# Wk in two column blocks, and M0 computed and evacuated block by block around the first transposes

### Which function is being tuned?

```python
h = relu(layernorm(x))                      # x: 16 graphs x 512 nodes x 256
q = h @ Wq.T + bq;  k = h @ Wk.T + bk;  v = h @ Wv.T + bv
w = adj * exp(q @ k.T)
x = x + (w / w.sum(axis=2)) @ v             # layer 0
h = relu(layernorm(x))
q1, k1 = split(h @ Wqk);  v1 = h @ Wv1
s = mask * sum(q1 * (adj @ (k1 * mask)), -1) / sqrt(256)
out = x + softmax(s)[:, :, None] * v1       # layer 1
```

### Which lines change?

Wk's columns are reordered on the host so that its two column blocks are contiguous in each partition, and it is loaded in two transfers of 128 KB (rows of 1 KB) with a semaphore each. TensorE waits for Wq alone, then does the score bias, then M0's block 0, the transposes, and M0's block 1. ScalarE casts M0's block 0 ahead of the two hTh and block 1 behind them; VectorE makes the low parts of both blocks ahead of the two hTl. The projection takes M0's blocks with a wait for each. One warm-up product of 19 is left out.

```diff
-    WARM_UPS = 19
+    WARM_UPS = 18
-        wk_rows = wk_sb[:].rearrange("p (k d) -> p k d", k=KD)
+        wk_blocks = wk_sb[:].rearrange("p (k q c) -> p k q c", k=KD, q=KD)
...
-            sp.dma_start(wq_sb[:], wq_cols).then_inc(w0_landed, DMA)
+            sp.dma_start(wq_sb[:], wq_cols).then_inc(wq_landed, DMA)
...
+            def M0_high(k):
+                act.wait_ge(m0_psum, k + 1)
+                nc.scalar.activation(M0h[:, k], ps[:, BANK_M0 + k, 0:D], ACT.Identity).then_inc(m0h_ready, 1)
...
-            nc.scalar.dma_start(wk_sb[:], wk).then_inc(w0_landed, DMA)
+            for k in range(KD):
+                cols = slice(k * D, (k + 1) * D)
+                nc.scalar.dma_start(wk_sb[:, cols], wk[:, cols]).then_inc(wk_landed[k], DMA)
 
             normalise1(first, TILES1[3])
-            act.wait_ge(m0_psum, 1)
-            nc.scalar.activation(M0h[:], ps[:, BANK_M0:BANK_M0 + KD, 0:D], ACT.Identity).then_inc(m0h_ready, 1)
+            M0_high(0)
             hT_high(first, 0)
             hT_high(first, 1)
+            M0_high(1)
...
+            def M0_low(k):
+                dve.wait_ge(m0h_ready, k + 1)
+                nc.vector.tensor_tensor(M0l[:, k], ps[:, BANK_M0 + k, 0:D], f32(M0h[:, k]), ALU.subtract
+                                        ).then_inc(m0_ready, 1)
...
-            dve.wait_ge(m0h_ready, 1)
-            nc.vector.tensor_tensor(M0l[:], ps[:, BANK_M0:BANK_M0 + KD, 0:D], f32(M0h[:]), ALU.subtract
-                                    ).then_inc(m0_ready, 1)
+            M0_low(0)
+            M0_low(1)
             hT_low(first, 0)
             hT_low(first, 1)
-            dve.wait_ge(w0_landed, 2 * DMA)
+            dve.wait_ge(wq_landed, DMA)
...
-            dve.wait_ge(m0_psum, 1)
+            dve.wait_ge(m0_psum, KD)
...
-                pe.wait_ge(high_sem, n.count(KD, 1))
-                for k in range(KD):
-                    high(k, 0)
-                pe.wait_ge(high_sem, n.count(KD, 2))
-                for k in range(KD):
-                    high(k, 1)
+                for q in range(KD):
+                    if weight_sem is not None:
+                        pe.wait_ge(weight_sem, q + 1)
+                    pe.wait_ge(high_sem, n.count(KD, q + 1))
+                    for k in range(KD):
+                        high(k, q)
...
-            pe.wait_ge(w0_landed, 2 * DMA)
-            for k in range(KD):
-                mm = accumulate(ps[:, BANK_M0 + k, 0:D + 1],
-                                [(wk_rows[:, q, k * P:(k + 1) * P], wq_bq[:, q]) for q in range(KD)])
-            mm.then_inc(m0_psum, 1)
-            pe.wait_ge(const_ready, 3)
-            transpose_first_h()
...
+            def joint_weight(k):
+                pe.wait_ge(wk_landed[k], DMA)
+                accumulate(ps[:, BANK_M0 + k, 0:D + 1], [(wk_blocks[:, k, q], wq_bq[:, q]) for q in range(KD)]
+                           ).then_inc(m0_psum, 1)
+
+            pe.wait_ge(wq_landed, DMA)
+            score_bias()
+            joint_weight(0)
+            pe.wait_ge(const_ready, 3)
+            transpose_first_h()
+            joint_weight(1)
...
-            score_bias()
-            pe.wait_ge(m0_ready, 1)
-            project_s(first)
+            project_s(first, m0_ready)
```

More of the change, by code:

```diff
@@ L132, in graph_layers_kernel @@
         mask_landed = [sem(f"mask_landed{i}") for i in range(B)]
-        w0_landed, wqk_landed = sem("w0_landed"), sem("wqk_landed")
+        wq_landed, wk_landed, wqk_landed = sem("wq_landed"), [sem(f"wk_landed{k}") for k in range(KD)], sem("wqk_landed")
         wv_landed, wv1_landed, bv_landed = sem("wv_landed"), sem("wv1_landed"), sem("bv_landed")
@@ L668, in transpose_h2, with project @@
                 transposed(xn2, h2T_psum)
-            def project(n, weight, h, bank, high_sem, low_sem, done):
+            def project(n, weight, h, bank, high_sem, low_sem, done, weight_sem=None):
                 (wh, wl), (hh, hl) = weight, h
@@ L800, in score_bias, with project_s @@
                 mm.then_inc(bias_psum, 1)
-            def project_s(n):
-                project(n, (M0h, M0l), hT[n.number], BANK_SPROJ[n.number], hTh_ready, hTl_ready, sT_psum)
+            def joint_weight(k):
[8 more added lines that the diff above has]
+            joint_weight(1)
+            def project_s(n, weight_sem=None):
+                project(n, (M0h, M0l), hT[n.number], BANK_SPROJ[n.number], hTh_ready, hTl_ready, sT_psum, weight_sem)
             def project_s2(n):
                 project(n, (M1h, M1l), h2T[n.number], BANK_S2PROJ[n.number], h2Th_ready, h2Tl_ready, s2T_psum)
-            score_bias()
-            pe.wait_ge(m0_ready, 1)
-            project_s(first)
+            project_s(first, m0_ready)
             pe.wait_ge(bqbk_ready, 2)
@@ L895 @@
     shared = {
-        "wk": np.reshape(by_partition(L0_gnn_Wk_w), (P, -1)), "wvT": np.transpose(L0_gnn_Wv_w), "bv": L0_gnn_Wv_b,
+        "wk": np.reshape(np.swapaxes(np.reshape(by_partition(L0_gnn_Wk_w), (P, 2, 2, P)), 1, 2), (P, -1)), "wvT": np.transpose(L0_gnn_Wv_w), "bv": L0_gnn_Wv_b,
         "wqkT": np.transpose(L1_gnn_Wqk), "wv1": L1_gnn_Wv,
```

### What did one profiled run look like?

The page is one execution under the profiler, slowest core; times in us unless marked ns, Lnnn a source line. Parts: engine busy times, 40 slices in busy tenths (PEclk is TensorE's granted clock), DMA queues, the critical chain, the costliest instruction groups (busy, mean ns, idle before and its releaser), DMA issues.

```text
span 78.6 us, 1227 instructions; the slowest of 8 cores (77.8 to 78.6 us)
## 1 busy us (share of the span) xinstructions
PE 72.5 (92%) x444; PEld 64.5 (82%) x444; DVE 54.6 (70%) x154; ACT 32.2 (41%) x61; POOL 23.7 (30%) x27
## 2 busy tenths in 40 slices
PE   4995599999999999999999999999999999999920
PEld 4994498897787899999978789998889868899910
DVE  0098119979799926998886998788898460953540
ACT  0600346379997809001569875000055070315200
POOL 4025000050994000000589999200700000307300
PEclk9999999999999999999999999999999999999999
DMA  0989997898899999720000000000000000000573
GB/s 7 271 143 198 257 264 132 131 343 225 224 265 302 308 196 204 263 96 0 0 0 0 4 0 0 0 0 0 0 0 8 0 0 0 0 0 14 193 256 71
DMA packets 6101, 8.59 MB, mean 109 GB/s; under 512 B 336, under 2 KB 3536, under 8 KB 6096
## 3 DMA queue, kind: packets, MB, share of 16 engines
q1 hardware_dynamic: 5680, 8.00, 39.0%
q10 hardware_dynamic: 416, 0.52, 2.3%
HBM read 7.48 MB, written 1.05 MB: 109 GB/s over the span
## 4 chain that ended last, share of the span: by engine, by line
PE 84%; DMA 9%; POOL 1%; ACT 1%; issue 1%; DVE 1%; POOLq 0%
PE ps L638 78%; DMA wk_sb<-wk 9%; PE ps L645 3%; PE ps L656 1%; ACT s2Th L303 1%; DVE x L628 1%; POOL ident L240 0%; PE ps L778 0%; PE ps L770 0%; POOL ones L236 0%; PE ps L774 0%; POOL ident L237 0%; PE ps L813 0%; POOLq L240 0%; POOL neg_half L238 0%
## 5 line engine op out<-in xcount | busy, mean ns | idle before, releaser
L213 POOL TENSOR_TENSOR rstd<-ve,neg_half 128x4 f32<-128x4 f32 x3 | 3.5, 1175 | 27.5 <-DVE ve L404 27.5
L229 POOL TENSOR_TENSOR adj_in<-adj_in,mask_all 128x512 f32<-128x512 f32 x8 | 10.0, 1287 | 1.1 <-DVE xn L424 1.1
L638 PE MATMUL ps<-vh,Ph 128*128 128x258 f32 x32 | 8.1, 285 | 0.0
L638 PE MATMUL ps<-vl,Ph 128*128 128x256 f32 x32 | 8.0, 282 | 0.0
L234 POOL TENSOR_TENSOR x<-sv,x 128x256 f32<-128x256 f32 x4 | 2.9, 733 | 14.1 <-ACT sv L317 14.0
L783 PE MATMUL ps<-ones 128*128 128x128 f32 x38 | 6.1, 335 | 1.0 <-POOL ones L236 1.0
L783 PEld LDWEIGHTS ps<-ones 128*128 128x128 f32 x38 | 5.9, 248 | 1.0 <-POOL ones L236 1.0
L460 DVE TENSOR_TENSOR ps<-ps,adjT_in 128x512 f32<-128x512 f32 x8 | 5.6, 696 | 1.6 <-ACT ps L291 1.6
L638 PE MATMUL ps<-hTh,sTh 128*128 128x512 f32 x16 | 6.6, 412 | 0.0
L638 PE MATMUL ps<-hTl,sTh 128*128 128x512 f32 x16 | 6.3, 395 | 0.0
L638 PE MATMUL ps<-hTh,sTl 128*128 128x512 f32 x16 | 6.3, 395 | 0.0
(11 more groups left out here) (140 smaller groups left out, 200.2 us busy)
## 6 DMA issues: line engine op xcount, KB each, us to landing
adjT_in<-adjT SPq DMA_DIRECT2D x2, 1024.0 KB, 15.7
adj_in<-adj SPq DMA_DIRECT2D x2, 1024.0 KB, 17.6
x_in<-x SPq DMA_DIRECT2D x1, 512.0 KB, 7.6
wqkT_sb<-wqkT SPq DMA_DIRECT2D x1, 512.0 KB, 8.8
mask_all<-nodemask SPq DMA_DIRECT2D x2, 256.0 KB, 17.2
out<-x SPq DMA_DIRECT2D x2, 256.0 KB, 2.9
out<-x SPq DMA_DIRECT2D x4, 128.0 KB, 2.3
wq_sb<-wq_cols SPq DMA_DIRECT2D x1, 262.0 KB, 5.1
```

The source lines that it names most:

```text
L213: nc.gpsimd.tensor_tensor(rstd[:], ve[:], neg_half[:], ALU.pow).then_inc(rstd_sem, 1)
L229: nc.gpsimd.tensor_tensor(adj_t, adj_t, mask_all[n.number][:], ALU.mult).then_inc(adjm_ready, 1)
L638: mm = nc.tensor.matmul(out_ap, stationary, moving, start=begins and i == 0, stop=ends and i == len(pairs) - 1)
```

### How long did it take before?

| what | us |
|---|---|
| median of 3 runs | 80.85 |
| the profiled execution | 80.6 |
| its span, slowest core (core 3) | 78.6 |
| spans of the 8 cores | 77.8 to 78.6 |
| TensorE busy | 72.5 (92%) |
| VectorE busy | 54.6 (70%) |
| ScalarE busy | 32.2 (41%) |
| GpSimd busy | 23.7 (30%) |

### What happened to the run time?

Change in run time: +1.3%.

The changed kernel took 82.08 us, the median of 4 runs (81.83 to 82.95), against 81.04 us (80.8 to 81.36) for the kernel before in 4 runs. The ratio is 1.013, with a 95% interval of 1.0087 to 1.0173: slower by about 1.0 us, where 80.2 us had been predicted, and outside the range of 79.6 to 80.9. Every ratio here leaves out executions in which one die runs over 1% longer than the other at a lower clock, and those over 1.5% above the fastest of the same kernel.

The account below looks back on a forecast made before the run. The prediction took the start to be bound by Wk's landing, then by VectorE. With hTl ending 0.7 us sooner, 80.85 - 0.7 gives 80.15, taken as 80.2 us for blocks landing a little late; range 79.6 to 80.9.

Parts of the forecast that it names:

- that Wq lands at 6.8 us, and the score bias is done at 7.7: Start of the kernel: Wq lands at 6.8 us (1.67 plus 5.1), and TensorE does the score bias until 7.7.
- the forecast 12.75: End of the two hTl on VectorE: about 12.75 us instead of 13.47, 0.7 us sooner.
- The idle time in front of M0, 1.69 us: TensorE before M0: idles 1.69 us until Wk is in, about 8.7 us; the score bias waits only for Wq.
- The split of M0: M0 around the transposes: first half until 8.7 us, transposes until about 9.6 instead of 11.62, second half until 10.6.
- VectorE is the gate in front of the scores: Between hTl and the scores: VectorE works from 13.47 to 18.45 us with 0.46 idle; scores start at 18.51.
- TensorE's surplus: TensorE at the projection: gains about 1.3 us, more than VectorE's 0.7, and the surplus becomes idle time before the scores.
- the shift was kept: From the scores to the end: TensorE hardly idles, so what hTl gains, 0.7 us, is kept.
- The rival that was named: Wk's load: 1 KB rows lose queue share, second block near 10.7 us, hTl 13.8 or later, 81.2 us; no separate chance.

Follow-up runs that it names:

- the repeat: The changed kernel again, nothing edited, on another chip, against the kernel before: 81.61 us against 80.62, ratio 1.0115 (1.0076 to 1.0154).

### Why was the prediction wrong?

**The main cause.** The score-bias products were moved ahead of M0 to run while Wk was still missing, but there is hardly any such time: Wq, which they need, lands only 0.1 to 0.5 us before Wk. With this move alone, the path from TensorE's first product after the warm-ups to the first score grew from 9.77 to 10.66 us on all eight cores, as M0 starts 0.89 us behind the first of the bias products. About 0.3 us of this is wait that they do fill. The rest, 0.6 us, is loss: the first score came 10.70 us after Wq's landing instead of 10.11 (the old order with a semaphore for each weight), and the mean span of the cores near full clock was 79.08 us instead of 78.47. The kernel with this move alone took 82.23 us in the median of six executions, and 81.56 in the median of the three that its ratio of 1.0096 rests on. With this move alone taken back from the changed kernel it took 81.0 us, where the kernel before has 80.94.

**The step that failed: that Wq lands at 6.8 us, and the score bias is done at 7.7.** This came from the DMA view, which showed 5.1 us from issue to landing for Wq and 7.0 for Wk. In the kernel before both transfers count up the same semaphore: its trace has the 16th of the 32 increments at 6.74 us, which is the 5.1 us behind the issue, and the last at 8.70. So 5.1 us is only the time at which the shared count stood at 16. With a semaphore each, and nothing else changed, Wq took 6.0 to 7.8 us on the eight cores and Wk was 0.1 to 0.5 us behind. In the changed kernel TensorE's first product started at 8.60 us on the core that had been read, 1.8 us later than forecast. hTl, the low part of the transposed h, ended there at 14.45 instead of the forecast 12.75, 1.7 us later: the schedule behind the start had about the right length, and one wrong moment moved it as a whole. The Trainium skill states the rule behind it, in "DMA: Bandwidth & Descriptors", section "Why a DMA increments its semaphore by 16 and not by 1": only the full count of a transfer says that its data has landed, and where two transfers in flight share a semaphore, the early completions of one can fill the count for the other. The 5.1 us with the shared semaphore, against 6.0 us and more with a separate one, agrees with it. The kernel itself was never at fault, since it waited for 32.

**The idle time in front of M0, 1.69 us, was read as a wait for Wk alone.** The bias products were to run in it. The trace named Wk as the releaser, and it was the last to come, but by 0.1 to 0.5 us. The wait was for both, so work that needs Wq could use only these last tenths of it.

**The split of M0 gains nothing.** The prediction compared its sum with the old one from two different starts and so hid this. Measured from the first product, hTl started 3.44 us later before (8.74 to 12.18) and 3.67 us later in the changed kernel with the bias put back (8.59 to 12.26). The old order finishes both blocks first, and their casts and low parts run beside the transposes and hTh. In the new order ScalarE gets to the second block only 2.92 us after the start (8.59 to 11.51), and its cast of 0.38 and low part of 0.42 us stand in front of hTl. That is 0.23 us more, in full at six of eight cores. Against it stands that the first product need not wait for the second block of Wk, which landed 0.2 to 0.8 us behind the first. With the bias put back the two nearly cancel: the mean span was 78.53 us against 78.47. That the one pays for the other is worked out from the trace; no run takes them apart.

**What the loss adds up to.** 0.89 and 0.23 us together are the 1.12 us by which the path has grown, but the path of the changed kernel also begins earlier, at Wq's landing. Counted from that landing the first score comes after 10.92 to 10.94 us on six cores, 0.8 us more than the 10.11 us with a semaphore each and the old order. The mean span of the cores grew by 0.77 us in the repeat of the measurement. The time, which is that of the slowest core, grew by 1.04 us in the first measurement and by 0.99 in the repeat. In the repeat the interval of the ratio (1.0076 to 1.0154) goes from 0.6 to 1.2 us and holds both figures, so it isn't shown that the slowest core loses more than the mean.

**What was right.** VectorE is the gate in front of the scores: from the end of hTl to the first score it is 5.04 us before and after. TensorE's surplus did turn into idle time there, 0.84 instead of 0.23 us. And from there to the end the shift was kept: the rest of the span took 60.0 to 60.3 us before, and 59.8 to 60.4 on seven of the eight cores after.

**The rival that was named did not happen either.** It had the second block of Wk landing near 10.7 us because of its 1 KB rows, and the time at 81.2 us. The measured 82.08 us is nearer to it, but not for its reason. With the blocks alone, in the old order, the latest start on any core was 9.42 us, and the ratio to the kernel before was 1.0007 (0.9978 to 1.0036). The blocks are neutral, and no block came ahead of Wq.

**A second, smaller part is the clock, and it stays open.** In three of the first four executions of the changed kernel one core had a mean clock of 0.979. In the profiled one this core had half the clock from about 10.0 to 13.4 us, behind an idle wait of 0.94 us and the bias products of one column, and its path was 1.68 us longer. This raises the median of these four a little, but the fourth execution, without it, still took 81.83 us, and in the repeat the kernel was 0.99 us slower with no such core in four executions. So it isn't the main cause. It was seen only in kernels with the bias first: a clock of 0.973 to 0.979 in 3 of 6 executions of that move alone, but in none of the 29 executions, counted in the ratios, of the three kernels with the bias in its old place. What sets it off isn't shown. In the profiled execution another core waited longer, 1.51 us, ahead of the same products and kept the full clock, and on the chip of the repeat it occurred neither with 18 warm-ups nor with 23.

### What carries over to other kernels?

Before moving work "into a wait", find out when each of the things waited for arrives: a transfer that shares its semaphore with another has no landing time of its own in a trace, and one run with a semaphore each settles it. Measure a reordering from one and the same event to the gate behind it, such as the landing of an input: in the old order the path was the same to 0.03 us on all cores, while its start scattered by 0.8 us and more. Where the reordering changes what the first product waits for, a path counted from that product makes the loss look larger, here 1.12 us instead of 0.8. And in splitting a product to hand over its first part early, ask where the last part now stands: the old order may already hide its evacuation under other work.

### What did the runs show of the hardware?

- Two loads of 262 and 256 KB, issued at the same moment (1.68 us) on two queues, landed within 0.1 to 0.5 us of each other on every core, whether that was at 7.9 or at 9.6 us. The Trainium skill says, in "DMA: Bandwidth & Descriptors", section "Queues, rings and completion order", that each DMA engine takes turns between the queues that have work; the equal landing fits it, though no run here shows the turns themselves.
- Half the bytes didn't land in half the time: of the two blocks of 128 KB beside the same load of Wq, the first came no earlier than Wq did on any of the eight cores (5.5 to 7.0 us from issue to landing for Wq).
- The same products of one column, with 8 weight loads of 0.97 us in all, cost nothing behind M0, where ScalarE and VectorE are still splitting M0 and hT: from the end of hTl to the first score it was 5.04 us with them behind M0 and with them in front. In front of M0 they delay it by 0.89 us from their start, of which 0.6 us stays as loss.
- One core of eight had half the clock for 3.4 us in the profiled execution of the changed kernel, and a mean clock of 0.979 over its span. In the three executions with such a core it ended 0.3 to 1.2 us behind the next.
